# A new order of work in a pipelined two-layer transformer loop, and attention's value sums as four column tiles

## What was changed

In both value sums, four heads (attention 1: four pairs) stand side by side in columns 0 to T of the bank with their full sums; the last two heads (two pairs) stand in columns T to 2T as two partial sums each, one for each half of the keys (attention 1: one for each head of a pair), in rows 0 to 63 and 64 to 127. The projection's second weight tile holds rows 128 to 191 of the weights twice, one copy under the other, so its product adds the two partial sums. The instructions of a sum keep their number. Both sums wait for all their copied probabilities first.

In TensorE's order the last two units of attention 0's transposes come ahead of the feed-forward's first product, and k of the next sequence comes after both v products. VectorE makes the first norm's statistics a round earlier and in mid-round, copies `probs1T_5` ahead of the scaling of attention 0, and copies `probs0T_2` and `probs0T_3` ahead of the projection's sum. GpSimd's part of that norm moves along. The loop's peeled rounds at the end grow by one.

```diff
-N_WEIGHTS = 12
+N_WEIGHTS = 16
-        + [("scores1_0", 2, 0), ("hid_a", 1, 6), ("hid_b", 1, 7), ("proj1", 3, 5), ("probs0T_2", 0, 3), ("probs0T_3", 0, 4)]
+        + [("scores1_0", 2, 0), ("probs0T_2", 0, 3), ("probs0T_3", 0, 4), ("hid_a", 1, 6), ("hid_b", 1, 7), ("proj1", 3, 5)]
...
-    wo_s = cut(DH, 2, D)
+    wo_s = cut(128, 2, D)
...
-        with eng.Fori(4, B - 1) as i:
+        with eng.Fori(4, B - 2) as i:
             body(i)
-        for i in range(B - 1, B + 3):
+        for i in range(B - 2, B + 3):
...
+            def load_halves(dst, src):
+                load(dst[:, 0, :], src[0:128, :], weights_in)
+                for p0 in (0, 64):
+                    load(dst[p0:p0 + 64, 1, :], src[128:D, :], weights_in)
...
GpSimd's body:
-                if runs(i, -1):
-                    inv_std(0, at(2))
...
                 if runs(i, 0):
                     over_sum0(1, at)
                     over_sum0(3, at)
+                if runs(i, -2):
+                    inv_std(0, at(3))
...
TensorE, weigh0:
-                    for m in range(2):
-                        have(pe, f"probs0T_{m}", at)
-                        have(pe, f"probs0T_{2 + m}", at)
-                        for kt in range(2):
-                            for r in range(3):
-                                hd = 3 * m + r
-                                op = mm(b[32 * r:32 * r + 32, m * T:(m + 1) * T], v0[:, kt, 32 * hd:32 * hd + 32],
-                                        p0T[:, kt, hd, :], start=(kt == 0), stop=(kt == 1))
+                    for u in range(4):
+                        have(pe, f"probs0T_{u}", at)
+                    for kt in range(2):
+                        for r in range(4):
+                            mm(b[32 * r:32 * r + 32, 0:T], v0[:, kt, 32 * r:32 * r + 32],
+                               p0T[:, kt, r, :], start=(kt == 0), stop=(kt == 1))
+                    for r in range(4):
+                        hd, kt = 4 + r % 2, r // 2
+                        op = mm(b[32 * r:32 * r + 32, T:2 * T], v0[:, kt, 32 * hd:32 * hd + 32],
+                                p0T[:, kt, hd, :], start=True, stop=True)
...
weigh1:
-                    for m in range(2):
-                        for u in ((0, 2, 3), (1, 4, 5))[m]:
-                            have(pe, f"probs1T_{u}", at)
-                        for odd in range(2):
-                            for r in range(3):
-                                hd = 6 * m + 2 * r + odd
-                                mm(b[32 * r:32 * r + 32, m * T:(m + 1) * T], v1[:, 0, hd, :], p1aT[:, hd, :],
-                                   start=(odd == 0), stop=False)
...
+                    for u in range(6):
+                        have(pe, f"probs1T_{u}", at)
+                    for odd in range(2):
+                        for r in range(4):
+                            hd = 2 * r + odd
+                            mm(b[32 * r:32 * r + 32, 0:T], v1[:, 0, hd, :], p1aT[:, hd, :],
+                               start=(odd == 0), stop=False)
...
+                    for r in range(4):
+                        hd = 8 + 2 * (r % 2) + r // 2
+                        mm(b[32 * r:32 * r + 32, T:2 * T], v1[:, 0, hd, :], p1aT[:, hd, :], start=True, stop=False)
...
TensorE's body:
+                if runs(i, 0):
+                    probs0(2)
+                    probs0(3)
                 if runs(i, 1):
                     have(pe, "x2T", at)
                     a_bank, b_bank = free("hid_a"), free("hid_b")
...
                     project("proj1", att1, w_proj_s)
-                if runs(i, 0):
-                    probs0(2)
-                    probs0(3)
...
-                    q_bank, k_bank, v_bank = free("q0"), free("k0"), free("v0")
+                    q_bank = free("q0")
                     whole(q_bank, wq_s, 0, x1T, 0, 2)
-                    whole(k_bank, wk_s, 0, x1T, 1, 2)
+                    v_bank = free("v0")
                     whole_v(v_bank, wv_s, 0, x1T, 0)
...
                     whole_v(v1_bank, w_attn_s, 2 * D, x3T, 1)
                 if runs(i, -1):
+                    k_bank = free("k0")
+                    whole(k_bank, wk_s, 0, x1T, 1, 2)
...
VectorE's body:
-                if runs(i, -1):
-                    norm_stats(0, i + 1, stats_made[0])
-                    norm_var(0, stats_made[0], at(1), at(2))
                 if runs(i, 0):
                     top0(0, at)
...
                     top0(1, at)
+                if runs(i, 3):
+                    take_probs("probs1T_5", p1T_unit(5), probs_bank("probs1T_5"), at)
+                if runs(i, 0):
                     invert0(0, at)
                     over_sum0(0, at)
-                if runs(i, 3):
-                    take_probs("probs1T_5", p1T_unit(5), probs_bank("probs1T_5"), at)
...
                     top1(0, at)
-                if runs(i, 3):
-                    wait(dve, proj_bias_added, at(-2))
-                    add_rows("proj1", i - 3, at)
-                    norm_stats(3, i - 3, stats_made[3])
-                    norm_var(3, stats_made[3], at(-2), at(-2))
+                if runs(i, -2):
+                    norm_stats(0, i + 2, stats_made[0])
+                    norm_var(0, stats_made[0], at(2), at(3))
+                if runs(i, 0):
+                    take_probs("probs0T_2", p0T_unit(2), p0_bank("probs0T_2"), at)
+                    take_probs("probs0T_3", p0T_unit(3), p0_bank("probs0T_3"), at)
                 if runs(i, 2):
                     invert1(0, at)
...
-                if runs(i, 0):
-                    take_probs("probs0T_2", p0T_unit(2), p0_bank("probs0T_2"), at)
-                    take_probs("probs0T_3", p0T_unit(3), p0_bank("probs0T_3"), at)
+                if runs(i, 3):
+                    wait(dve, proj_bias_added, at(-2))
+                    add_rows("proj1", i - 3, at)
+                    norm_stats(3, i - 3, stats_made[3])
+                    norm_var(3, stats_made[3], at(-2), at(-2))
```

More of the change, by code:

```diff
@@ L140, in program @@
     w_attn_s = cut(128, 2, 3 * D)
-    w_proj_s = cut(DH, 2, D)
+    w_proj_s = cut(128, 2, D)
     w_router_s = cut(128, 2, E)
@@ L177, in program @@
     inv1 = cut(HT, 2, H1)
-    att0 = cut(DH, 2 * T)
-    att1 = cut(DH, 2 * T)
+    att0 = cut(128, 2 * T)
+    att1 = cut(128, 2 * T)
     nmax0 = cut(HT, 2, H0)
@@ L343, in counter @@
             return lambda k, by=1: by * i + k
-        value = {(k, 1): eng.snap(i + k) for k in range(-3, 3)}
+        value = {(k, 1): eng.snap(i + k) for k in range(-3, 4)}
         for k in thirds:
@@ L591, in _ @@
             place_patches(sp, 0)
-            load(wo_s, wo.rearrange("(c p) n -> p c n", p=DH), weights_in)
+            load_halves(wo_s, wo)
             load_spans(ffn_in_s, ffn_in, weights_in)
@@ L600, in _ @@
             load(proj_bias_s, proj_bias, weights_in)
-            load(w_proj_s, w_proj.rearrange("(c p) n -> p c n", p=DH), weights_in)
+            load_halves(w_proj_s, w_proj)
             for b0 in range(8, B, 8):
@@ L629, in _ @@
             inv_std(0, 1)
+            inv_std(0, 2)
             def over_sum0(u, at):
@@ L847, in weigh1 @@
                     b = free("att1")
-                    for m in range(2):
-                        for u in ((0, 2, 3), (1, 4, 5))[m]:
-                            have(pe, f"probs1T_{u}", at)
-                        for odd in range(2):
-                            for r in range(3):
-                                hd = 6 * m + 2 * r + odd
-                                mm(b[32 * r:32 * r + 32, m * T:(m + 1) * T], v1[:, 0, hd, :], p1aT[:, hd, :],
-                                   start=(odd == 0), stop=False)
[L856 to L860, removed]
+                    for u in range(6):
[5 more added lines that the diff above has]
+                               start=(odd == 0), stop=False)
+                    for odd in range(2):
+                        for r in range(4):
+                            hd = 2 * r + odd
+                            mm(b[32 * r:32 * r + 32, HT:T], v1[:, 1, hd, :], p1bT[:, hd, :],
+                               start=False, stop=(odd == 1))
+                    for r in range(4):
+                        hd = 8 + 2 * (r % 2) + r // 2
+                        mm(b[32 * r:32 * r + 32, T:2 * T], v1[:, 0, hd, :], p1aT[:, hd, :], start=True, stop=False)
+                    for r in range(4):
+                        hd = 8 + 2 * (r % 2) + r // 2
+                        op = mm(b[32 * r:32 * r + 32, T + HT:2 * T], v1[:, 1, hd, :], p1bT[:, hd, :],
+                                start=False, stop=True)
                     op.then_inc(full["att1"], 1)
@@ L1118, in _ @@
             take_k0(bank[1])
+            norm_stats(0, 1, stats_made[0])
+            norm_var(0, stats_made[0], 1, 2)
             def body(i):
@@ L1174, in body @@
                     top1(0, at)
+                if runs(i, -2):
[4 more added lines that the diff above has]
```

(10 more changed lines are left out.)

## What the kernel has to compute

```python
h = concatenate([patches @ W.T + b + pos_embed, txt], axis=1)     # 32 x 164 x 192
h = h + attn0(layernorm(h))      # 6 heads of 32, query-dependent shift, softmax, @ Wo.T
h = h + ffn(layernorm(h))        # gelu, 192 -> 768 -> 192
h = h + attn1(layernorm(h))      # 12 heads of 16, causal softmax, @ w_proj + b_proj
h = h + moe(layernorm(h))        # 8 experts, top 2, with capacity
# in both attentions:
out = einsum('bhqk,bhkd->bhqd', softmax(scores), v)
out = out.transpose(0, 2, 1, 3).reshape(b, t, d)
```

## Baseline

| what | before |
|---|---|
| time, median of 3 | 1740.63 us |
| time of the profiled execution | 1739.73 us |
| its span | 1737.9 us |
| TensorE matmul busy over the span | 1557.3 us (90%) |
| VectorE busy | 873.7 us (50%) |
| ScalarE busy | 878.6 us (51%) |
| GpSimd busy | 774.3 us (45%) |
| TensorE busy in 400 to 700 us, granted clock | 278.49 of 300 us, 1.00 |
| TensorE busy in 1240 to 1738 us (experts), granted clock | 444.92 of 498 us, 0.95 |

### Profiler output for the unedited kernel

The page is one execution under the profiler, slowest core; times in us unless marked ns, Lnnn a source line. Parts: engine busy times, 40 slices in busy tenths (PEclk is TensorE's granted clock), DMA queues, the critical chain, the costliest instruction groups (busy, mean ns, idle before and its releaser), DMA issues. The chain is left out here.

```text
span 1737.9 us, 39926 instructions
## 1 busy us (share of the span) xinstructions
PE 1557.3 (90%) x14640; PEld 1354.2 (78%) x14640; DVE 873.7 (50%) x2553; ACT 878.6 (51%) x3300; POOL 774.3 (45%) x690
## 2 busy tenths in 40 slices
PE   6789999999999999999999998869889999999990
PEld 6677777777777777777777776658778999999990
DVE  2466776776676676676677677553120221110011
ACT  1367667667667667667767765422222333233320
POOL 0233343333333343343343343333687777787135
PEclk9689999999999999999999998759999999999995
DMA  9960000000000000000000000136232333333221
GB/s 250 294 214 2 1 0 0 0 0 0 0 0 0 0 0 0 0 0 0 0 0 0 0 0 1 45 111 184 68 73 72 91 80 76 80 92 75 59 58 43
DMA packets 101300, 85.61 MB, mean 49 GB/s; under 512 B 33032, under 2 KB 94981, under 8 KB 101252
## 3 DMA queue, kind: packets, MB, share of 16 engines
q1 hardware_dynamic: 60996, 58.11, 11.5%
q0 software_dynamic: 32768, 16.63, 4.6%
q10 hardware_dynamic: 7488, 10.23, 1.9%
HBM read 40.80 MB, written 42.76 MB: 48 GB/s over the span
## 5 line engine op out<-in xcount | busy, mean ns | idle before, releaser
L639 POOL TENSOR_TENSOR arena<-arena 82x492 f32<-82x492 f32 x180 | 178.9, 1007 | 423.2 <-DVE arena L1076 423.2
L1282 ACT ACTIVATE arena<-bank,arena 82x82 f32<-82x82 f32 (+1 forms) x768 | 264.3, 359 | 161.1 <-DVE arena L1066 161.1
L1460 PE MATMUL bank<-arena 128*104 128x192 f32 x1536 | 265.2, 329 | 0.0
L1460 PEld LDWEIGHTS bank<-arena 128*104 128x104 f32 x1536 | 245.3, 170 | 15.8 <-issue 15.8
L1256 ACT ACTIVATE arena<-bank 82x492 f32<-82x492 f32 (+1 forms) x318 | 157.2, 516 | 180.0 <-PE bank L828 103.7
L1440 PE MATMUL bank<-arena 128*128 128x208 f32 (+1 forms) x1536 | 231.7, 351 | 0.0
L1440 PEld LDWEIGHTS bank<-arena 128*128 128x128 f32 (+1 forms) x1536 | 200.6, 191 | 16.3 <-issue 16.1
L1399 POOL DMA_INDIRECT arena<-slots_out,from_slot_g x128 | 187.4, 1464 | 46.2 <-issue 44.3
L528 POOL DMA_INDIRECT slots_in<-arena,to_slot_g x128 | 181.1, 1415 | 49.7 <-issue 47.7
L1504 DVE SCALAR_TENSOR_TENSOR arena<-arena,h 82x192 f32<-82x192 f32 x64 | 22.6, 411 | 307.4 <-DMA arena<-slots_out,from_slot_g 307.4
L627 POOL TENSOR_TENSOR arena<-arena,con 82x2 f32<-82x2 f32 x128 | 89.3, 698 | 161.9 <-DVE arena L1032 159.1
(11 more groups left out here) (120 smaller groups left out, 2548.7 us busy)
## 6 DMA issues: line engine op xcount, KB each, us to landing
slots_in<-arena SPq DMA_DIRECT2D x1, 9984.0 KB, 34.8
slots_out<-arena SPq DMA_DIRECT2D x1, 9984.0 KB, 65.0
arena<-slots_in SPq DMA_DIRECT2D x64, 156.0 KB
slots_out<-arena ACTq DMA_DIRECT2D x64, 156.0 KB
arena<-in_wi SPq DMA_DIRECT2D x16, 384.0 KB, 5.9
arena<-in_wo_moe SPq DMA_DIRECT2D x8, 576.0 KB, 7.7
out<-arena SPq DMA_DIRECT2D x16, 240.0 KB
arena<-in_patchesT SPq DMA_DIRECT2D x2, 1296.0 KB, 10.9
```

The source lines that it names most:

```text
L639: P.tensor_tensor(rows, rows, inv, ALU.mult).then_inc(p1_made[u], 1)
L1282: op = A(dst[:, hd, :], bank[r][0:HT, n * w:(n + 1) * w], ACT.Exp, bias=nmax1[:, t, hd:hd + 1], accum_out=sum1[:, t, hd:hd + 1])
L1460: op = mm(y_banks[e % 2][0:CT, t * D:(t + 1) * D], hidT[e % 2][:, m, t * CT:(t + 1) * CT], wo_moe_s[e][:, m, :], start=(m == 0), stop=(m = ...
```

## Timing with the edit

Faster: a run takes 3.6% less time than it did.

The kernel takes 1677.74 us after the change (median of 4 runs, 1674.69 to 1684.72) against 1741.71 us for the kernel before, timed beside it. The ratio is 0.9638, with a 95% interval of 0.9607 to 0.9670: 64 us faster. The profiled execution took 1684.72 us, the slowest of the four; its span was 1682.7 us.

The account below looks back on a forecast made before the run. It took TensorE to bound the loop, at 33.3 us a round. Gains of 0.6 + 0.4 + 0.3 + 0.6 - 0.2 = 1.7 us, times 32, gave 54 us; it took 50 off, predicting 1690 us (1670 to 1720).

Parts of the forecast that it names:

- The wait at the first attention's value sum: At `weigh0`: the 1.0 us a round waiting for VectorE's copies of the last transposed probabilities goes; 0.6 us counted as gain.
- the wait for the gelu behind it: At the feed-forward's second product, behind `weigh0`: it would reach the gelu some 0.4 us too early, an estimate.
- The statistics of the first norm, moved out of the head of VectorE's round: Head of VectorE's round: row maxima start sooner, so the 0.4 us wait at L776 should go.
- The later request for bank 7: At L709 (q, k, v): asking for bank 7 later should remove the 0.3 us wait.
- Four column tiles: In `weigh0` and `weigh1`: 48 wide instructions a round fall from 48 to 36 ns, gaining 0.6 us; half-wide ones gain nothing.
- The wait that the fours bring to the second sum: At `weigh1`: waiting for all six copies before its first product gives back 0.2 us a round.
- The way to the other side: Fours no faster than threes, `weigh1` waiting 1 us longer, gelu 1.5 us later: about 1755 us; chance of slower 0.06.

## Review

### Why the prediction came out right, and which of its steps did not

**The main cause.** The new orders made the gain; the column tiles made none of it. With the new orders and three tiles the kernel took 1670.1 us, with four 1677.7 us, against 1742 us before. With the four tiles and the old orders it took 1918.0 us. In a round of the loop, 32.91 us before, the orders alone took off 2.54 us, where the prediction had 1.3 (0.6 at the first attention's sum, 0.4 at the second scores, 0.3 at bank 7); the tiles then added 0.22 us, where it had 0.4 off. The forecast of 1690 us (1670 to 1720) held the time in part by luck: three terms were too small, and one was for a gain that did not come.

**The wait at the first attention's value sum: right; the wait for the gelu behind it belongs to the tiles.** It was expected to go (0.95 us of waiting; I had 1.0, from dividing 19 waits by 18 rounds) and to leave a wait of some 0.4 us for the gelu behind it. It went, and 0.30 us for the gelu came. With three tiles under the same orders no wait for the gelu came at all, so the 0.30 us is what the quicker sum of the fours runs into. With the last transposes alone put back behind the projection, the kernel took 1743.1 us, as long as before the change. That is more than the wait: in rounds where TensorE kept its clock the loss was 1.28 us, and the half clock behind the wait made it 2.46 us in the mean. With three tiles the same edit cost 45 us (1715.1 against 1670.1), and its rounds that kept the clock took 31.43 us. So of the 2.54 us that the orders took off, 1.06 us hang on the place of the transposes, and 1.48 us come without it. The rest of the 65 us that the edit cost with four tiles is the longer wait of the fours, 1.62 us, and the clock.

**The statistics of the first norm, moved out of the head of VectorE's round: right in kind, too small.** I counted 0.4 us, the wait of the second scores for the exponentials. With the statistics alone put back the kernel took 1709.2 us, 0.82 us a round more. Most of what I missed, 0.32 us, was a wait that TensorE's list of waits did not show. It stood in the timeline before the change, as 0.32 us of waiting for VectorE at the weight loads of the last six of attention 1's transposes, and at no matmul: these twelve took 1.22 us to the next start, 0.91 after.

**The later request for bank 7: right in kind, too small.** I counted the 0.3 us that the products of q, k, v waited for this bank; the stretch became 0.48 us shorter. This part was not run alone. 0.30 us came back in front of the logits, a step that the prediction did not have. There ScalarE's copy of q, which frees the logits' bank, ends at 728.06 us and the logits start at 728.20; that the one waits for the other is read from the program and not tested.

**Four column tiles, 0.6 us a round: wrong.** The step took work saved on TensorE for time saved. The work did shrink, a little more than I said: under the same orders `weigh1` took 1.81 us with threes and 1.40 us with fours. The wide products came as forecast, from 0.58 / 12 = 48 ns apiece to 0.56 / 16 = 35 ns (36 expected). The half-wide ones gained too. I had taken 38 ns apiece for an issue floor, but had divided the length of their row, which runs on past the start of the next; by their starts twelve passed in 703.85 to 704.13 us with threes, 23.3 ns apiece, and sixteen in 706.49 to 706.77 us with fours, 17.5 ns apiece. The Trainium skill, TensorEngine Tiling (Array Packing), Key Properties, says that different tiles can load weights and multiply in parallel. The trace agrees: the spacing of the products times the number of tiles side by side is 70 ns for a half-wide product in threes and in fours, and 145 and 140 ns for a wide one, so the fourth tile took about a quarter off. But in the first attention the saved time is spent at the gelu (2.38 us with threes and 2.40 us with fours for the same stretch), and in the second it is spent waiting 0.70 us for the last copy, which the threes did not need at their start. Net, the fours cost 0.22 us a round (30.59 against 30.37). With the fours' wait at the second sum split in two steps the kernel took 1670.6 us, level with the threes: the sum ended 0.56 us sooner, and 0.37 us of that went at once to the next transposes, which wait for GpSimd's scaling.

**The wait that the fours bring to the second sum, 0.2 us: right.** It grew from 0.53 to 0.70 us a round. Against the threes under the same orders, which do not wait there at all, it is the whole 0.70 us.

**The way to the other side was misjudged.** I gave it 1755 us, from longer waits alone. The danger of longer waits was the clock. With the four tiles and the old orders TensorE waited 1.5 us twice a round, and behind the first of the two the granted clock was 0.53 for 10 us. The round went from 32.9 us to 39.0 us and the kernel to 1918 us. The new orders hold the waits of a steady round at 0.70 and 0.30 us, and there the clock stayed at 1.00; behind the one wait of 0.98 us past the steady rounds it fell to 0.50, which cost 4.8 us. The Trainium skill, TensorE: Matmul & The Clock Gate, Why this matters for your kernels, advises against idle gaps between bursts of matmuls for this reason. The gaps that it names are longer than any in this loop; the traces agree in kind, and show the half clock behind gaps of 0.98 to 1.62 us already.

Summed up as the stretches of TensorE's round show it: -0.94 us around the first attention's sum, -0.75 from the logits to the second attention's sum, -0.48 at q, k, v, -0.44 in the second attention's sum, +0.30 ahead of the logits and +0.04 between the two sums give -2.27 us a round, where the prediction had -1.7; 32 rounds of 2.32 us would be 74 us, and 64 were measured. The start of the experts came 66.6 us sooner. In the profiled execution, the slowest of the four (1684.7 us), the experts' part took 11.4 us longer than before (636.4 against 625.0 us). Its clock was 0.82 in the 50 us from 1096 us on, where it had been 0.96 in the like stretch before. With the new orders and three tiles that part took 1671.0 - 1038.2 = 632.8 us, so 7.8 of the 11.4 us stand there as well, without the tiles. The cause is not shown.

### What to carry to other kernels

Packing small matmuls more densely pays only where TensorE is what ends the stretch; ask first what the step behind the packed one waits for, and whether the denser packing needs all its inputs at once. Look for waits at the weight loads as well as at the matmuls, since a bank that comes free late shows there. Price a wait of TensorE of a microsecond or more at what it does to the clock behind it, and not at its own length alone. When a change has several parts, run them apart: here one of them cost time, and the sum hid it.

### What was not expected of the hardware

The granted clock fell behind single waits of about a microsecond: behind one of 0.98 us in the kernel after, behind waits of 1.06 us in 7 of 17 rounds, and behind waits of 1.62 us in 12 of 17. Twenty-four matmuls of the feed-forward then took up to 5.81 us instead of 4.13. Behind the wait of 0.95 us that every round of the kernel before has, it stayed at 1.00 from 400 to 1000 us. With the four tiles and the old orders, two waits of 1.5 us in each round stood with a mean clock of 0.85 from 400 to 1000 us, and the kernel took 176 us more. The half-wide column-tiled matmuls passed at 23.3 ns apiece in threes and at 17.5 ns in fours: times the number of tiles side by side, 70 ns either way.
